# Register loads of the sorted tiles' rows and experts without the range check

## The chip, the cores and the metric

The kernel runs on one core of a Trainium2 chip. The metric is the device time of one execution in microseconds. Before the change three runs took 1420.84, 1421.16 and 1421.83 us, median 1421.16.

## The reference

Two blocks are computed for 32 batches of 100 tokens of width 256 (3200 tokens): a gated cross-attention and a gated mixture of experts. Cut to what matters:

```python
def xattn(h, ctx, mask, ...):            # h: layernorm(x), ctx: 32 x 1444 x 256, 16 heads of 16
    q, k, v = proj(h, Wq, bq), proj(ctx, Wk, bk), proj(ctx, Wv, bv)
    scores = clip(where(mask > 0.5, q @ k.T / 4, -1e4), -50, 50)
    delta = rs * ((softmax(scores) @ v) @ Wo.T + bo)
    return (delta - mean) / sqrt(var + 1e-5) * ln_gamma + ln_beta

def ffn(h, router_w, gate_w, up_w, down_w):   # h: layernorm(x), 8 experts, hidden width 176
    logits = h @ router_w.T
    expert = argmax(logits)                   # of the two best only the first is used
    weight = softmax(top2(logits))[0]
    return weight * ((silu(h @ gate_w[expert].T) * (h @ up_w[expert].T)) @ down_w[expert].T)

x = x + tanh(g_xattn) * xattn(layernorm(x), ctx, mask, ...)
x = x + tanh(g_ffn) * ffn(layernorm(x), ...)
```

So every token goes through one expert of eight, and which one is known only at run time.

## The kernel before, in words

The program is written by hand, engine by engine: each engine has its own block of code with explicit waits on counting semaphores, and the order of the instructions on an engine is the order of the code. Nothing is scheduled automatically.

**Attention, the first 1317 us.** The 32 batches run one after the other, 27 of them in a hardware loop. In each, TensorE projects keys and values, forms scores and weighs values; ScalarE takes the exponential, VectorE clips and splits operands. As soon as a batch's tokens have their attention output, VectorE chooses each token's expert and computes a slot for it, and GpSimd scatters the token's record (the row of 256 numbers, its norm factors, weight and token number) with an indirect DMA into the DRAM tensor `rec_d` (L622), in which every expert has a region of its own. So the records end up sorted by expert.

**The table.** When all are routed, VectorE works out a table `tab` of 2 x 32 integers (L1077 to L1085). For each of the `NJ` = 32 sorted tiles of 128 records it holds, in row 0, which row tile of `rec_d` to read, and in row 1, which expert's weights to use. The semaphore `tab_ready` tells that it is there.

**The sorted stage, the last 100 us.** For each tile j:
- SP (the sync engine) starts the DMA of the 128 records into `recs` (L503), at a row address held in a register. There are `NS` = 8 buffers, so from the ninth tile on it waits for tile j - 8 to be finished (`y_ready`, `dest_ready`).
- ScalarE normalises them (`xsn`, L1252). TensorE transposes (L1500), VectorE and ScalarE make a high and a low part (L1259, L1091), TensorE multiplies with the gate and up weights of the expert, picked by a register (L1285), ScalarE and VectorE form silu(gate) * up (L1265, L1099). TensorE transposes that (L1517), it is split again (L1271, L1104), and TensorE multiplies with the down weights (L1285). VectorE adds the residual (`y_out`, L1113).
- GpSimd computes the token numbers `dest` (L658) and scatters `y_out` into the output with an indirect DMA (L664).

TensorE works on four tiles at a time: in step t it transposes tile t, multiplies gate and up of tile t - 1, transposes the hidden of tile t - 2 and multiplies down of tile t - 3.

**The registers.** Both SP and TensorE read the table in two lots of `QUAD` = 16: before tile 0 and before tile 16. One call, `values_load_multi_w_load_instructions`, issues one `TENSOR_LOAD` that fills 16 registers of the engine from `tab`. It is at L497 for SP and at L1532 for TensorE. SP's first one stands behind four waits, the last of which is on the scatter of the last batch. TensorE's first one stands behind the wait on `tab_ready`, its second one between the down product of tile 12 and the transposes of tile 16. Both are executed by the engine's sequencer, in order with the instructions that it hands out.

Of the kernel before, what the change touches and what calls it, by code (L numbers as in the profile page):

```python
# [33 lines left out]
P = 128  # L34
B, S, T, D = 32, 100, 1444, 256
H, HD = 16, 16
E, I = 8, 176
# [48 lines left out]
ROWS = E * REGION * P  # L86
# [3 lines left out]
QUAD = 16  # L90


def build(nc, x, ctx_t, mask_t, g_xattn, g_ffn, wq, bq, wk, bk, wv, bv, wo, bo, gamma, beta, rs, router,
# [6 lines left out]
    def sb(stack, name, shape, dt=F32):  # L100
        return stack.enter_context(nc.sbuf_tensor(name, shape, dt))

    with top:
# [33 lines left out]
        tab = sb(top, "tab", [1, 2, NJ], I32)  # L137
# [274 lines left out]
        def _(sp):  # L412
# [35 lines left out]
            for j in range(G):  # L448
                for x_ in range(HR):
                    n, at = (G * x_ + j) * HD, j * RT + x_ * HD  # L450
# [44 lines left out]
            for j in range(NJ):  # L495
                if j % QUAD == 0:
                    _, rows = nc.values_load_multi_w_load_instructions(  # L497
                        tab[0:1, 0, j:j + QUAD], engines=[mybir.EngineType.SP], min_val=0, max_val=ROWS // P - 1)
                row = rows[j % QUAD]
                if j >= NS:  # L500
                    sp.wait_ge(y_ready, j - NS + 1)
                    sp.wait_ge(dest_ready, j - NS + 1)
                sp.dma_start(recs[:, j % NS], rec_d[bass.ds(row * P, P), :]).then_inc(rec_loaded[j % NS], 16)  # L503
# [775 lines left out]
        def _(pe):  # L1279
# [215 lines left out]
            def transpose_input(j):  # L1495
                pe.wait_ge(xsn_ready, j + 1)
                if j >= 2:
                    pe.wait_ge(xs_lo, j - 1)
                for kc in range(KC):
                    last = pe.transpose(xst_ps(j % 2)[:, kc * P:(kc + 1) * P], xsn[:, j % 2, kc * P:(kc + 1) * P],  # L1500
                                        ident[:])
                last.then_inc(xsn_transposed, 1)

            def gate_up(j, e):
                pe.wait_ge(xs_lo, j + 1)
                if j >= 2:
                    pe.wait_ge(act_ready, j - 1)
                parts(gu_ps(j % 2), lambda p, kc: xs_p[:, j % 2, p, kc],
                      lambda p, kc: w_gu[:, p, kc, bass.ds(e, 1)].rearrange("p o n -> p (o n)"), KC
                      ).then_inc(gu_done, 1)  # L1510

            def transpose_hidden(j):
                pe.wait_ge(act_ready, j + 1)
                if j >= 2:
                    pe.wait_ge(actt_lo, j - 1)
                for f in range(KC):
                    last = pe.transpose(actt_ps(j % 2)[:, f * P:(f + 1) * P], act[:, j % 2, f * P:(f + 1) * P],  # L1517
                                        ident[:])
                last.then_inc(act_transposed, 1)

            def down_proj(j, e):
                pe.wait_ge(actt_lo, j + 1)
                if j >= 2:
                    pe.wait_ge(y_ready, j - 1)
                parts(down_ps(j % 2), lambda p, f: actt_p[:, j % 2, p, f],
                      lambda p, f: (w_da, w_db)[f][:, p, bass.ds(e, 1)].rearrange("p o n -> p (o n)"), KC
                      ).then_inc(down_done, 1)
            expert = {}
            for t in range(NJ + 3):
                if t < NJ:  # L1530
                    if t % QUAD == 0:
                        _, found = nc.values_load_multi_w_load_instructions(  # L1532
                            tab[0:1, 1, t:t + QUAD], engines=[mybir.EngineType.PE], min_val=0, max_val=E - 1)
                        expert.update((t + q, v) for q, v in enumerate(found))
                    transpose_input(t)
                if 0 <= t - 1 < NJ:
                    gate_up(t - 1, expert[t - 1])
                if 0 <= t - 2 < NJ:
                    transpose_hidden(t - 2)
                if t - 3 >= 0:  # L1540
                    down_proj(t - 3, expert.pop(t - 3))
# [51 lines left out]
```

## Time and profile before

| | before |
|---|---|
| median of the timed runs | 1421.16 us (1420.84 to 1421.83) |
| profiled execution | 1420.11 us, of which the span of its instructions 1418.4 us |
| TensorE matmul busy | 1346.0 us (95%) |
| TensorE weight load busy | 1220.9 us (86%) |
| VectorE busy | 1165.7 us (82%) |
| ScalarE busy | 957.6 us (68%) |
| GpSimd busy | 436.1 us (31%) |
| mean granted TensorE clock | 0.978 of full speed |

The page divides the span into 40 equal slices of 35.5 us and gives each engine's busy share in tenths. TensorE shows 9 (90% or more) in nearly every slice but the first two and, near the end, 6, 5, 8 and 7. The last three slices are the sorted stage, and the one ahead of them is where the last batches are routed. The line PEclk shows full clock there but for the slices with 7, 6 and 8. In the chain of waits, "issue" is time in which an engine waited for nothing that the profile can name, and a q behind an engine's name (SPq, POOLq, PEldq) is its sequencer. Instructions of a sequencer, the register loads among them, are not counted as busy.

### The profile page before, as it was taken

Reading aid. Unit: us, or ns where it says so; the run is one execution under the profiler, and the core shown is the slowest. Engines: PE = TensorE matmul, PEld = TensorE weight load, DVE = VectorE, ACT = ScalarE, POOL = GpSimd, SP = SyncE. Lnnn points to the kernel's source line nnn. Section 1 sums busy time; section 2 is a strip of 40 time slices with the busy share of each in tenths; the row PEclk is TensorE's granted clock in tenths of the full one; section 3 lists DMA queues with packets and bytes.
Section 4 is the critical chain, followed back from the end, with each engine's and each line's share of the span. In section 5 each row is a group of like instructions: output and inputs, shape, how many; then the busy total and the mean of one; then the engine's idle time right before and its main releaser. Section 6 shows DMA issues by size and latency. Waiting matters only on the chain.

```text
span 1418.4 us, 64984 instructions
## 1 busy us (share of the span) xinstructions
PE 1346.0 (95%) x26488; PEld 1220.9 (86%) x26488; DVE 1165.7 (82%) x2401; ACT 957.6 (68%) x1046; POOL 436.1 (31%) x552
## 2 busy tenths in 40 slices
PE   4889999999999999999999999999999999996587
PEld 4778999998999999999999999999999999995586
DVE  7588888888888888888888888888888888886455
ACT  2466777777777777777777777777777777774454
POOL 3386233223322222222332222222222233211245
PEclk9999999999999999999999999999999999997698
DMA  6322222222222212222222222211222222210231
GB/s 185 130 81 83 78 68 78 78 65 77 78 67 77 71 47 75 75 78 67 78 78 64 78 78 67 78 59 56 78 75 70 74 78 71 71 41 5 65 97 61
DMA packets 72609, 105.46 MB, mean 74 GB/s; under 512 B 7463, under 2 KB 52882, under 8 KB 72563
## 3 DMA queue, kind: packets, MB, share of 16 engines
q1 hardware_dynamic: 67682, 97.79, 22.9%
q0 software_dynamic: 3584, 6.62, 1.5%
q8 instruction: 33, 0.54, 0.2%
q10 hardware_dynamic: 1296, 0.41, 0.1%
q14 instruction: 14, 0.11, 0.0%
HBM read 64.10 MB, written 41.60 MB: 75 GB/s over the span
## 4 chain that ended last, share of the span: by engine, by line
PE 89%; DVE 4%; DMA 2%; SPq 1%; issue 1%; ACT 1%; POOL 1%; POOLq 0%; ACTq 0%; DVEq 0%
PE ps L1285 44%; PE ps L1358 21%; PE ps L1379 19%; PE ps L1405 2%; DVE ex L808 1%; ACT ex L1187 1%; PE ps L1394 1%; DMA at_raw<-ctx_t 1%; PE ps L1500 1%; DMA mask_i<-mask_t 1%; PE ps L1517 1%; DVE hs L702 0%; PE ps L1388 0%; DVE hst_p L708 0%; PE ps L1400 0%
## 5 line engine op out<-in xcount | busy, mean ns | idle before, releaser
L1187 ACT ACTIVATE ex<-ps,m_bias,m_scale 120x1600 f32<-120x1600 f32 (+1 forms) x384 | 648.2, 1688 | 167.2 <-PE ps L1358 164.7
L808 DVE TENSOR_SCALAR ex<-ex 120x1600 f32<-120x1600 f32 (+1 forms) x384 | 389.3, 1014 | 108.0 <-ACT ex L1187 108.0
L1358 PE MATMUL ps<-qbd,kt_p 32*120 32x200 f32 (+1 forms) x9216 | 340.4, 278 | 6.5 <-ACT ex L1187 5.9
L1358 PEld LDWEIGHTS ps<-qbd,kt_p 32*120 32x120 f32 (+1 forms) x9216 | 273.9, 179 | 76.7 <-ACT ex L1187 35.5
L1285 PE MATMUL ps<-wv_p,at_p 128*120 128x256 f32 (+1 forms) x2304 | 323.5, 290 | 5.1 <-DVE kt_p L769 4.7
L1285 PEld LDWEIGHTS ps<-wv_p,at_p 128*120 128x120 f32 (+1 forms) x2304 | 285.3, 183 | 23.4 <-DVE kt_p L769 9.9
L1285 PE MATMUL ps<-at_p,wk_p 128*128 128x362 f32 x1536 | 304.4, 340 | 0.0
L1285 PEld LDWEIGHTS ps<-at_p,wk_p 128*128 128x128 f32 x1536 | 249.6, 189 | 13.1
L622 POOL DMA_INDIRECT rec_d<-rec,slot_u x32 | 46.5, 1453 | 673.8 <-DVE slot_u L939 622.4
L1379 PE MATMUL ps<-ex,v_pair 120*17 120x100 f32 x8192 | 199.7, 249 | 0.0
L1379 PEld LDWEIGHTS ps<-ex,v_pair 120*17 120x17 f32 x8192 | 180.0, 98 | 0.6 <-issue 0.4
L761 DVE TENSOR_TENSOR at_p<-at_raw,at_p 128x722 fp32r<-128x722 f32 x126 | 129.0, 1024 | 5.4 <-ACT at_p L1175 5.4
L1160 ACT ACTIVATE kt_p<-ps,bk_sb 128x362 fp32r<-128x362 f32 x128 | 72.1, 563 | 75.0 <-PE ps L1285 75.0
L1168 ACT COPY v_last<-ps 121x256 f32<-121x256 f32 x128 | 47.8, 374 | 107.3 <-PE ps L1285 107.3
L1379 PE MATMUL ps<-ex,v_last 121*17 121x100 f32 x4096 | 113.5, 251 | 2.1 <-DVE ex L808 2.1
L1175 ACT CAST at_p<-at_raw 128x722 fp32r<-128x722 f32 x126 | 98.7, 783 | 5.6 <-DMA at_raw<-ctx_t 5.6
L790 DVE COPY v_pair<-ps 120x512 f32<-120x512 f32 x128 | 87.3, 682 | 15.2 <-PE ps L1285 13.6
L1379 PEld LDWEIGHTS ps<-ex,v_last 121*17 121x17 f32 x4096 | 83.4, 97 | 15.3 <-DVE ex L808 2.3
L769 DVE SCALAR_TENSOR_TENSOR kt_p<-ps,bk_sb,kt_p 128x362 fp32r<-128x362 f32 x128 | 76.2, 595 | 4.5
L767 DVE TENSOR_SCALAR kt_p<-ps,bk_sb 128x362 fp32r<-128x362 f32 x128 | 74.3, 580 | 2.4 <-PE ps L1285 2.2
L775 DVE SCALAR_TENSOR_TENSOR kt_p<-ps,bk_sb,kt_p 128x362 fp32r<-128x362 f32 x128 | 75.4, 589 | 0.4 <-ACT kt_p L1160 0.4
L543 POOL TENSOR_TENSOR qst<-qc,head_mask 128x200 fp32r<-128x200 f32 x64 | 61.6, 963 | 16.2 <-DVE qbd L782 16.2
(166 smaller groups left out, 1294.3 us busy)
## 6 DMA issues: line engine op xcount, KB each, us to landing
at_raw<-ctx_t SPq DMA_DIRECT2D x128, 361.0 KB, 3.0
rec_d<-zeros SPq DMA_DIRECT2D x32, 1040.0 KB, 5.8
recs<-rec_d SPq DMA_DIRECT2D x32, 130.0 KB, 2.1
x_all<-x SPq DMA_DIRECT2D x5, 640.0 KB, 10.7
x_in<-x SPq DMA_DIRECT2D x32, 100.0 KB
w_gu<-w_ffn SPq DMA_DIRECT2D x8, 352.0 KB, 5.5
rec_d<-rec,slot_u POOLq DMA_INDIRECT x32, 2.9
out<-y_out,dest POOLq DMA_INDIRECT x32, 2.5
```

Source lines behind the costliest of these rows:

```text
L761: dve.tensor_tensor(at_p[:, s, 1, :, 0:CHUNK], at_raw[:], at_p[:, s, 0, :, 0:CHUNK].bitcast(F32), ALU.subtract).then_inc(at_lo, 1)
L767: dve.tensor_scalar(hi, kps(0), bk_sb[:, 0:1], None, ALU.add).then_inc(k_hi0, 1)
L769: dve.scalar_tensor_tensor(out=lo, in0=kps(0), scalar=bk_sb[:, 0:1], in1=hi.bitcast(F32), op0=ALU.add, op1=ALU.subtract).then_inc(k_ready, 1)
L775: dve.scalar_tensor_tensor(out=lo, in0=kps(1), scalar=bk_sb[:, 1:2], in1=hi.bitcast(F32), op0=ALU.add, op1=ALU.subtract).then_inc(k_ready, 1)
L790: dve.tensor_copy(v_pair[0:n, c % 2, :, :, 0:HD], ps[0:n, 0, 0:2 * D].rearrange("p (t h d) -> p t h d", t=2, h=H)).then_inc(v_pair_ready, 1)
L808: dve.tensor_scalar(e, e, EXP_LO, EXP_HI, ALU.max, ALU.min).then_inc(clipped, 1)
L1160: ac.activation(kt_p[:, 0, c % 2, 1], kps(1), ACT.Identity, bias=bk_sb[:, 1:2]).then_inc(k_hi1, 1)
L1175: ac.copy(at_p[:, s, 0, :, 0:CHUNK], at_raw[:]).then_inc(at_hi, 1)
L1187: ac.activation(ex[0:n, u % NE], sps[0:n], ACT.Exp, bias=column(m_bias, n, t, g), scale=column(m_scale, n, t, g)).then_inc(exped, 1)
L1285: last = pe.matmul(dst, lhs(a, k), rhs(b, k), start=q == 0, stop=q == len(todo) - 1)
L1358: last = pe.matmul(sps[0:n, i, m * HR * S:(m + 1) * HR * S], kt_p[rows, x_, c % 2, m, o:o + n], qbd[rows, y, m].rearrange("p h s -> p (h s ...
L1379: last = pe.matmul(ctx_ps(half)[32 * j:32 * j + VW, s * S:(s + 1) * S], vals, ex[0:n, u % NE, i, col:col + S], start=u % HALF == 0 and s = ...
```

## The change

Both calls get the argument `skip_runtime_bounds_check_because`. [...] The load itself stays, and so does everything else. The values are in range by construction: an expert is a sum of seven comparisons, and a row tile a count within a region.

```diff
                     _, rows = nc.values_load_multi_w_load_instructions(
-                        tab[0:1, 0, j:j + QUAD], engines=[mybir.EngineType.SP], min_val=0, max_val=ROWS // P - 1)
+                        tab[0:1, 0, j:j + QUAD], engines=[mybir.EngineType.SP], min_val=0, max_val=ROWS // P - 1,
+                        skip_runtime_bounds_check_because="a row tile is a count of at most 31 within a region")
...
                         _, found = nc.values_load_multi_w_load_instructions(
-                            tab[0:1, 1, t:t + QUAD], engines=[mybir.EngineType.PE], min_val=0, max_val=E - 1)
+                            tab[0:1, 1, t:t + QUAD], engines=[mybir.EngineType.PE], min_val=0, max_val=E - 1,
+                            skip_runtime_bounds_check_because="an expert is a sum of seven comparisons")
```

On SP, where the sorted stage begins, this stands in the program before (an ISA is an instruction of the sequencer; 32 of them are the 16 pairs):

```order
L436 DMA x_in<-x 100x256 [waits x1_ready]
L497 TENSOR_LOAD tab [waits tab_ready,scattered,clipped,pv_done]
L497 ISA x32
L503 ISA
L503 DMA recs<-rec_d 128x260
L503 ISA
L503 DMA recs<-rec_d 128x260
```

And after, where the lines behind the first edit have moved by one:

```order
L436 DMA x_in<-x 100x256 [waits x1_ready]
L497 TENSOR_LOAD tab [waits tab_ready,scattered,clipped,pv_done]
L504 ISA
L504 DMA recs<-rec_d 128x260
L504 ISA
L504 DMA recs<-rec_d 128x260
```

The first DMA of records now follows the load directly. The same 32 rows go at SP's second load, ahead of tile 16.

On TensorE, between the down product of tile 12 and the transposes of tile 16, before:

```order
L1285 MATMUL ps<-w_db,actt_p 128x256
L1285 REGISTER_ALU
L1285 MATMUL ps<-w_db,actt_p 128x256 x2
L1532 TENSOR_LOAD tab
L1532 ISA x32
L1500 MATMUL ps<-ident,xsn 128x128 [waits xs_lo,xsn_ready]
```

After:

```order
L1286 MATMUL ps<-w_db,actt_p 128x256
L1286 REGISTER_ALU
L1286 MATMUL ps<-w_db,actt_p 128x256 x2
L1533 TENSOR_LOAD tab
L1501 MATMUL ps<-ident,xsn 128x128 [waits xs_lo,xsn_ready]
```

Here too only the 32 sequencer instructions are gone, and as many at TensorE's first load, ahead of tile 0. On VectorE, ScalarE and GpSimd no instruction and no wait changes.

## Rows read from the trace of the kernel before

**Rows 1.** The page, first part: busy time, share of the span, instructions.
```profile
PE 1346.0 (95%) x26488; PEld 1220.9 (86%) x26488; DVE 1165.7 (82%) x2401; ACT 957.6 (68%) x1046; POOL 436.1 (31%) x552
```

**Rows 2.** Busy time by stretch: start:end, length, engines, granted clock, DMA share, GB/s.
```profile
20.00:1240.00 1220.00, 1201.89 (x24697) 1087.63 (x24699) 1043.14 (x2052) 864.30 (x867) 372.57 (x446) 1.00 0.25 74
...
1380.00:1400.00 20.00, 20.00 (x155) 19.80 (x154) 14.58 (x39) 13.61 (x39) 12.51 (x19) 1.00 0.34 104
```

**Rows 3.** The chain that ended last, from 1290 us: start, length, what.
```profile
1320.45 1.18 SPq L497
...
1325.91 2.04 DMA recs<-rec_d
1327.97 0.61 ACT xsn L1252
...
1362.65 4.84 issue
1367.49 0.66 PE ps L1500 x2
```

**Rows 4.** The same chain in finer pieces, 1316 to 1330 us.
```profile
1321.66 0.17 SPq L497
...
1325.74 0.06 SPq L503
```

**Rows 5.** Line L1532, 1362 to 1368 us: durations in ns min/median/max, first and last start.
```profile
L1532 PEldq FUSED_REGOPS  x16: 146/146/151, 1362.7 to 1367.0; - x16
L1532 PEldq SEQ_ASSERT  x16: 18/18/18, 1362.9 to 1367.2; - x16
L1532 PEldq TENSOR_LOAD <-tab x1: 1294/1294/1294, 1361.2 to 1361.2; - x1
```

**Rows 6.** TensorE in the sorted stage, order of time: start, length, operation.
```profile
1356.17 0.38 PE L1500 MATMUL ps<-ident,xsn 128*128 128x128 f32 x2
...
1360.38 0.38 PE L1500 MATMUL ps<-ident,xsn 128*128 128x128 f32 x2
...
1374.05 0.38 PE L1500 MATMUL ps<-ident,xsn 128*128 128x128 f32 x2
```

**Rows 7.** Busy time by short stretches around the clock's changes, columns as in rows 2.
```profile
1334.00:1335.00 1.00, 1.00 (x6) 0.93 (x5) 0.22 (x1) 0.31 (x2) 0.00 (x0) 0.52 0.00 0
1335.00:1336.00 1.00, 1.00 (x9) 1.00 (x8) 0.67 (x2) 1.00 (x4) 0.00 (x0) 1.00 0.00 0
...
1365.00:1367.40 2.40, 0.00 (x0) 0.00 (x0) 0.00 (x0) 0.00 (x0) 0.68 (x2) 0.64 0.28 91
...
1373.00:1374.00 1.00, 1.00 (x10) 0.98 (x9) 0.33 (x2) 0.59 (x2) 1.00 (x1) 1.00 0.49 130
```

**Rows 8.** GpSimd's scatters of tiles 0, 12, 13, 14 and 31, order of time.
```profile
1338.79 1.09 POOL L664 DMA_INDIRECT out<-y_out,dest  x1 [10.51 <-DVE y_out L1113]
...
1364.38 1.06 POOL L664 DMA_INDIRECT out<-y_out,dest  x1 [0.80 <-POOL dest L658]
...
1373.00 1.06 POOL L664 DMA_INDIRECT out<-y_out,dest  x1 [7.29 <-DVE y_out L1113]
...
1375.62 1.06 POOL L664 DMA_INDIRECT out<-y_out,dest  x1 [1.29 <-DVE y_out L1113]
...
1411.77 1.06 POOL L664 DMA_INDIRECT out<-y_out,dest  x1 [0.80 <-POOL dest L658]
```

**Rows 9.** VectorE's last step of tiles 0, 12 and 31, order of time.
```profile
1337.40 0.48 DVE L1113 SCALAR_TENSOR_TENSOR y_out<-ps,recs 128x256 f32<-128x256 f32 x1
...
1362.72 0.47 DVE L1113 SCALAR_TENSOR_TENSOR y_out<-ps,recs 128x256 f32<-128x256 f32 x1
...
1408.05 0.48 DVE L1113 SCALAR_TENSOR_TENSOR y_out<-ps,recs 128x256 f32<-128x256 f32 x1 [0.51 <-PE ps L1285]
```

**Rows 10.** ScalarE: the table load, and the normalising of tile 16.
```profile
1331.89 1.28 ACT L1265 ACT_TABLE_LOAD   x1
...
1361.08 0.60 ACT L1252 ACTIVATE xsn<-recs 128x256 f32<-128x256 f32 x1
```

**Rows 11.** Line L1532 over the whole span, columns as in rows 5.
```profile
L1532 PEldq FUSED_REGOPS  x32: 146/146/165, 1321.7 to 1367.0; - x32
```

## The prediction

> **What bounds the kernel now.** I read the page first. TensorE is busy for 95% of the span [rows 1], and in the long attention stretch for 1201.9 of 1220 us [rows 2]. The reader should see that nothing outside TensorE can matter there. The edits stand behind that stretch, so the second view is the table of stretches for the last 100 us: the sorted stage has TensorE full at 20.00 of 20 us in its second half [rows 2], with a hole somewhere in between.
>
> The third view is the chain of waits from 1290 us on. Two of its pieces belong to the edited lines. At 1320.45 the chain is on SP's sequencer at L497, and it stays there until the first DMA of records starts at 1325.91; nothing else in the program runs then, because every tile needs its records [rows 3, 4]. At 1362.65 it shows 4.84 us of "issue" on TensorE, ahead of the transposes of tile 16 [rows 3]. "Issue" is unnamed time, so the fourth view is line L1532 in that window: one load of 1.29 us from 1361.2, then 16 compares and 16 asserts from 1362.7 to 1367.2 [rows 5]. They fill the hole.
>
> The last view is GpSimd in order of time. Its scatter of tile 0 starts at 1338.79, that of tile 12 at 1364.38, which is (1364.38 - 1338.79) / 12 = 2.13 us a tile; from tile 14 to tile 31 it is (1411.77 - 1375.62) / 17 = 2.126 us. Between them only tiles 13 and 14 waited for VectorE [rows 8]. TensorE goes at (1360.38 - 1356.17) / 2 = 2.105 us a tile [rows 6]. So GpSimd is the slower of the two by a hair. The last `y_out` is ready at 1408.05 + 0.48 = 1408.53, but its scatter starts only at 1411.77 [rows 8, 9]: 3.24 us later, where the scatter of tile 0 followed its `y_out` after 1338.79 - 1337.88 = 0.91. GpSimd's own chain sets the end, and TensorE is some 2.3 us ahead of it.
>
> **The change, part by part.**
>
> *SP's first load.* The first compare starts at 1321.66, the first instruction of the DMA's line at 1325.74 [rows 4]. That is 4.08 us for 16 pairs, 0.255 us each. All of it is on the path: the load ended behind the last record's landing, ScalarE's normalising starts right as the first records land, 1325.91 + 2.04 = 1327.95 against 1327.97 [rows 3]. The load stays at 1.18 us. ScalarE and TensorE have nothing else to do then. Term: -4.0, for the first register may still cost a wait that the compare now hides.
>
> *TensorE's first load.* Its checks begin at 1321.7 [rows 11], and at the 0.287 us a pair of the second lot ((1367.0 - 1362.7) / 15, [rows 5]) they last until 1321.7 + 16 x 0.287 = 1326.3. Before, that is hidden, since the normalised tile comes only at 1328.6. After the change the tile would come at 1324.5, so the checks would be late by 1.8 us if they stayed. They go too. Term: 0, and it protects the term above.
>
> *TensorE's second load.* The load runs from 1361.2 to 1362.5, while TensorE still works on what it was handed before, until 1362.65 [rows 3, 5]. So the load itself is already hidden, and the checks are what is seen. In the trace the transposes start 0.3 us behind the last assert (1367.2 to 1367.49, [rows 3, 5]). The same step behind the load gives 1362.5 + 0.3 = 1362.8: a gap of about 0.2 us where 4.84 stood. TensorE gains 4.6 us here.
>
> *The clock.* During the hole the granted clock falls to the lower level, 1.2 GHz: the mean is 0.64 between 1365.0 and 1367.4, and full again between 1373 and 1374 [rows 7]. So the first tiles behind the hole run slowly: from the transposes of tile 16 at 1367.49 to those of tile 18 at 1374.05 it takes 6.56 us, where two tiles at 2.4 GHz take 4.21 [rows 3, 6]. Without the hole 2.35 us more come back. TensorE's path is shorter by 4.6 + 2.35 = 7.0 us here.
>
> *What GpSimd makes of it.* Its scatter of tile 12 starts at 1364.38. At its own pace tile 31 would start 19 x 2.126 = 40.4 us later, at 1404.8, instead of at 1411.77 [rows 8]. That is 7.0 us less. Does TensorE keep ahead of it? `y_out` of tile 13 would begin at 1362.72 + 2.11 + 0.2 = 1365.0 [rows 9] and be done at 1365.5; with the 0.91 of tile 0 its scatter can start at 1366.4, and GpSimd is free for it at 1364.38 + 2.126 = 1366.5. It just keeps ahead, with 0.1 us to spare (0.3 without the gap). So GpSimd's path gives 7.0 too. At the end, `y_out` of tile 31 comes 4.0 + 7.0 us earlier and GpSimd as well, so the tail of 6.6 us behind the last scatter moves as it is.
>
> *SP's second load.* It lies beside the running tiles; tile 16 was normalised at 1361.08, in step with its neighbours [rows 10], and gets its records some 4 us earlier now. Term: 0. No cover is lost, since nothing was covered by these checks but SP's wait for tile 8.
>
> Sum: -4.0 - 7.0 = -11.0 us. The bounds: for SP's part -4.1 (the whole 4.08) and, if the register's first use waits for a further load time, -4.1 + 1.2 = -2.9. For the second part, -7.0 as the best, and -3.7 as worked out in the first rival. One thing more moves the first part. Before, TensorE starts at 1328.6 at 1.2 GHz and gets 2.4 GHz at 1335.0 [rows 7]. Its work now starts 4 us earlier, and the rise need not move by exactly that. If it comes earlier against the work, at most 1 us is gained, since ScalarE's table load until 1333.17 [rows 10] holds silu of tile 0 anyway. If it comes a tile later, that tile costs what one cost behind the hole, (6.56 - 4.21) = 2.35 us for two, mostly in the first: up to +1.8. I take 0 and keep -1.0 and +1.8.
>
> [...] The trace shows 16 registers filled in 1.29 us [rows 5]. [...]
>
> **The rivals.**
>
> *The load takes the place of the checks, and the clock still falls.* If TensorE's sequencer doesn't run ahead any more, the whole load of 1.3 us stands in the open and the clock's 2.35 us are paid again. GpSimd hides 0.3 of it: 1.3 + 2.35 - 0.3 = 3.3 us less gain, -7.7, so 1413.4 us. For it: GpSimd has no more cover than 0.3 us. Against it: the load overlapped fully in the trace, and in front of it nothing changes.
>
> *The clock rises later in the first tiles.* Then GpSimd's first scatter is late by 1.8, and as it sets the pace everything is: -9.2, or 1412.0. [...] Against it: TensorE's first burst comes in the same shape.
>
> *The checks cost nothing that comes back.* If what the first records really waited for were a register value that arrives 4 us behind the load, both gaps would stay: 1421. Against it: the compares that read these registers ran back to back, at 146 ns with a first of 165 [rows 11].
>
> *Slower.* The attention loop lies before the edits, but a program with 128 fewer instructions on two sequencers is laid out anew, and the allotment of registers may change. If each of 30 batches lost more than (11.0 + 2.8) / 30 = 0.46 us of its 41 us (1.1%) in fetching or register work, the kernel would be slower; at 1 us each, 1421.2 - 11 + 30 = 1440. For it: TensorE has 18 us of idle time in 1220 [rows 2] and no slack to hide it. Against it: the instructions up to the first load are the same, row by row.
>
> **How the numbers follow.** The sum is made against the profiled execution, 1420.11 us (span 1418.4): 1409.1. That execution lies 1.05 us below the median of the runs, 1421.16; against the median it is 1410.1, which I predict. Chances: the forecast 0.72, with a range of its own from 1408.6 to 1412 (the clock's bounds and half a microsecond of scatter between runs); the open load and the clock 0.12; the later clock 0.08; nothing comes back 0.04; slower 0.04. The range from 1408.0 to 1413.5 takes in the first two rivals. A change can be told from none here from about 0.2% on, 2.8 us; that gives 0.92 for faster, 0.04 for the same and 0.04 for slower.
>
> **What would show it.** In the profile of the changed kernel the first DMA of records starts within 0.3 us of the end of SP's load; the 4.84 us of issue are gone or under 0.4; the clock stays full from the first rise to the end of the products; and every scatter of GpSimd from the second on waits for its own `dest` alone, at 2.13 us a tile, with some 66.0 us from the first to the last against 72.98. I am wrong if a scatter in the middle waits for `y_out` again, if the clock falls after tile 12, or if the span before 1320 us changes.

## The result, and the profile after

| | before | after |
|---|---|---|
| median of six runs each | 1421.49 us (1420.84 to 1422.66) | 1410.88 us (1409.69 to 1411.91) |
| ratio of the runs | | 0.9923, 95% interval 0.9912 to 0.9933 |
| profiled execution, its span | 1420.11, 1418.4 us | 1410.82, 1408.6 us |

The kernel is 0.77% faster, 10.6 us. The forecast was 11.0 us less and 1410.1 us.

The span splits at five events that both traces show (before: [rows 3, 8] and the first transposes at 1328.63):

| stretch | before | after | difference |
|---|---|---|---|
| start to SP's first load | 1320.45 | 1321.33 | +0.88 |
| to the first DMA of records | 5.46 | 1.37 | -4.09 |
| to the first transposes | 2.72 | 2.76 | +0.04 |
| to the scatter of tile 0 | 10.16 | 10.54 | +0.38 |
| to the scatter of tile 31 | 72.98 | 65.99 | -6.99 |
| to the end | 6.63 | 6.61 | -0.02 |

The page of after, its first part (busy us, share, instructions; before: [rows 1]):

```profile
span 1408.6 us, 64856 instructions
PE 1343.6 (95%) x26488; PEld 1219.0 (87%) x26488; DVE 1163.6 (83%) x2401; ACT 957.4 (68%) x1046; POOL 435.4 (31%) x552
```

Line L1533 of after, TensorE's load (durations in ns, first and last start):

```profile
L1533 PEldq TENSOR_LOAD <-tab x2: 1278/1282/1287, 1321.2 to 1358.5; - x2
```

Of this line's three rows [rows 5] one is left. What has gone, here and at L497, is for each register one `FUSED_REGOPS`, median 146 ns on TensorE's sequencer, and one `SEQ_ASSERT`, 18 ns: the compare, the assert and, together, the pair of the prediction. What the two do with the register's value, and what would follow on one out of range, no run shows. It is 128 instructions fewer in all. None of them is in the busy times: PE and PEld count 26488 as before, and while the checks ran, from 1365.0 to 1367.4, both show 0.00 us busy [rows 5, 7]. The chain that ended last (start, length, what):

```profile
1321.33 1.18 SPq L497
...
1322.70 2.08 DMA recs<-rec_d
...
1359.19 0.71 PE ps L1286 x6
1359.91 0.03 issue
1359.94 0.41 PE ps L1501 x2
```

SP's load is followed by the DMA of records within 0.2 us of its end, 1322.51, where 4.3 us lay between them [rows 3, 4]. And the 4.84 us of issue ahead of tile 16 have become 0.03.

TensorE's clock after, columns as in [rows 2]:

```profile
1334.00:1357.00 23.00, 23.00 (x176) 22.76 (x175) 16.67 (x44) 15.84 (x44) 12.98 (x20) 1.00 0.38 112
1357.00:1363.00 6.00, 5.97 (x45) 5.70 (x45) 4.14 (x12) 3.85 (x12) 3.88 (x6) 1.00 0.37 104
1363.00:1398.00 35.00, 34.97 (x264) 34.13 (x262) 24.72 (x65) 21.98 (x61) 20.97 (x33) 1.00 0.33 97
```

The granted clock is 1.00 through all three. The profiles give it as a share of full speed alone: what the prediction and the expectations call 2.4 GHz and 1.2 GHz is read as 1.00 and 0.50, and no run shows it in GHz. In order of time, GpSimd's scatters of tiles 0, 12, 13 and 31 and VectorE's last `y_out`:

```profile
1336.00 1.09 POOL L665 DMA_INDIRECT out<-y_out,dest  x1 [10.88 <-DVE y_out L1114]
...
1361.60 1.07 POOL L665 DMA_INDIRECT out<-y_out,dest  x1 [0.80 <-POOL dest L659]
1363.72 1.06 POOL L665 DMA_INDIRECT out<-y_out,dest  x1 [0.80 <-POOL dest L659]
...
1398.27 0.48 DVE L1114 SCALAR_TENSOR_TENSOR y_out<-ps,recs 128x256 f32<-128x256 f32 x1 [0.52 <-PE ps L1286]
...
1401.99 1.06 POOL L665 DMA_INDIRECT out<-y_out,dest  x1 [0.80 <-POOL dest L659]
```

The profile puts the wait of every scatter but the first down to `dest`, GpSimd's own work (how far such a bracket can be trusted, the run with the token numbers ahead shows); the pace is (1401.99 - 1336.00) / 31 = 2.13 us. The last one starts 3.24 us behind the end of its `y_out`, as before [rows 8, 9]. Most of this distance arises in the last three tiles: the scatter of tile 28 starts 1.00 us behind its `y_out`, then `y_out` comes at 1.90, 1.24 and 1.00 us a tile, while GpSimd keeps its 2.13.

### The profile page after: what moved, and what is told of

Same layout as the page of the kernel before. It is cut to its first block, busy times and chain, and to the rows that moved or that the text cites. A ratio compares the mean times of both kernels' runs of the same rounds, so it can differ in the third digit from the quotient of the medians.

```text
span 1408.6 us, 64856 instructions
## 1 busy us (share of the span) xinstructions
PE 1343.6 (95%) x26488; PEld 1219.0 (87%) x26488; DVE 1163.6 (83%) x2401; ACT 957.4 (68%) x1046; POOL 435.4 (31%) x552
## 4 chain that ended last, share of the span: by engine, by line
PE 91%; DVE 4%; DMA 2%; SPq 1%; ACT 1%; issue 1%; POOL 1%; POOLq 0%; ACTq 0%; DVEq 0%
PE ps L1286 45%; PE ps L1359 22%; PE ps L1380 19%; PE ps L1406 2%; DVE ex L809 1%; PE ps L1395 1%; PE ps L1501 1%; DMA at_raw<-ctx_t 1%; ACT ex L1188 1%; DMA mask_i<-mask_t 1%; PE ps L1518 1%; DVE hst_p L709 0%; PE ps L1389 0%; SPq L425 0%; PE ps L1401 0%
```

## The experiments

All are compared with the kernel before, timed on the same chip beside them. "SP's load to the end" is read in the profile; it is 97.9 us before and 87.3 us after the change, and leaves out the attention stretch, whose end moves by some 2 us between profiles of kernels that are equal up to there (SP's first load starts at 1320.3 to 1322.4). The edits are shown against the changed kernel, but for the last experiment's.

**One half alone: only SP's checks go.** TensorE's call is as before.

```diff
-                            tab[0:1, 1, t:t + QUAD], ..., max_val=E - 1, skip_runtime_bounds_check_because=...)
+                            tab[0:1, 1, t:t + QUAD], ..., max_val=E - 1)
```

> Only SP's loads lose their checks; TensorE keeps both of its own. My theory (the terms are not additive): TensorE's checks ahead of tile 0 end some 6.0 us behind its load's start, so the first transposes start about 6.3 us after the start of SP's load, against 8.2 before and 4.1 with the whole change: a gain of 1.9 us, not 4.0. The hole ahead of tile 16 stays at 4.84 us, scatter 0 to scatter 31 stays at 73.0 us. Time 1419.3 us against 1421.3. Rival (TensorE's first checks hide behind something else, so the terms add): gain 4.0, time 1417.3.

Measured: 1419.11 us against 1420.52, ratio 0.9989 (0.9980 to 0.9999). SP's load to the end 95.5 us, 2.4 less than before. Scatter 0 to 31 is 72.97. Line L1533 from 1321 to 1330 us, and below it TensorE's first transposes, from the order of time:

```profile
L1533 PEldq FUSED_REGOPS  x16: 146/146/165, 1323.4 to 1327.7; - x16
L1533 PEldq SEQ_ASSERT  x16: 18/18/28, 1323.6 to 1327.9; - x16
L1533 PEldq TENSOR_LOAD <-tab x1: 1287/1287/1287, 1322.0 to 1322.0; - x1
```
```profile
1327.99 0.69 PE L1501 MATMUL ps<-ident,xsn 128*128 128x128 f32 x2 [10.59 <-issue]
```

The transposes start right behind the last assert and wait for "issue", no more for ScalarE. They come 5.9 us behind SP's load (1322.12), against 8.2 before and 4.1 after. So the terms are not additive: SP's 4.1 us are worth only 2.3 while TensorE's own checks stand. The medians differ by 1.4 us, with 0.1 to 2.8 by the interval, which leaves the rival's 4.0 out.

**The other half alone: only TensorE's checks go.**

```diff
-                        tab[0:1, 0, j:j + QUAD], ..., max_val=ROWS // P - 1, skip_runtime_bounds_check_because=...)
+                        tab[0:1, 0, j:j + QUAD], ..., max_val=ROWS // P - 1)
```

> Only TensorE's loads lose their checks; SP keeps its own. My theory: the first DMA of records still starts 5.46 us after the start of SP's load, the hole ahead of tile 16 shrinks to 0.2 us with the clock held at 2.4 GHz, and scatter 0 to scatter 31 takes 66.0 us instead of 73.0. SP's second lot of checks, which ended just in time for tile 16, stays hidden. Time 1414.3 us against 1421.3, a gain of 7.0. Rival (SP's second checks now deliver tile 16 late, as TensorE no longer waits): a gap of about 0.1 to 0.3 us at tile 16 more, and GpSimd's scatter 13 waits for y_out; gain 6.7 or less.

Measured: 1413.62 us against 1420.52, ratio 0.9956 (0.9939 to 0.9973), 6.9 less. Scatter 0 to 31 is 66.11. But the rival's mechanism is there as well. ScalarE, normalising tiles 15 and 16:

```profile
1358.90 0.60 ACT L1252 ACTIVATE xsn<-recs 128x256 f32<-128x256 f32 x1
1361.31 0.60 ACT L1252 ACTIVATE xsn<-recs 128x256 f32<-128x256 f32 x1 [0.20 <-DMA recs<-rec_d]
```

SP's second lot of checks ends at 1358.5, and tile 16's records land 0.2 us late, so the theory that these checks stay hidden was wrong by that much. It costs next to nothing, 66.11 against 65.99 with the whole change: TensorE's own load ahead of tile 16 ends only at 1362.5, when the tile, normalised at 1361.91, has long been there. It shows how thin the cover of SP's checks was.

**All but TensorE's checks ahead of tile 0.**

```diff
+                            skip_runtime_bounds_check_because="..." if t else None)
```

> The whole change but for TensorE's checks ahead of tile 0, which stay. My theory: these were free before and now cost 1.8 to 2.0 us, since the records come 4 us earlier: the first transposes start 6.3 us after the start of SP's load, scatter 0 to 31 takes 66.0 us. Time 1412.8 us, 1.9 above the changed kernel's 1410.9. Rival (hidden as before): 1410.9.

Measured: 1412.27 us against 1420.52, ratio 0.9943 (0.9927 to 0.9960). SP's load to the end 89.4 us, 2.1 more than with the whole change; the first transposes come 5.9 us behind the load instead of 4.1. Checks that the kernel before hid completely cost 1.8 us once what hid them is gone. Of the other 0.3 us, 0.26 lie between scatter 0 and 31 (66.25), where the gap ahead of tile 16 is 0.15 us in the chain instead of 0.03.

**What sets the end: token numbers one tile ahead on GpSimd.**

```diff
+            find_token(0)
             for j in range(NJ):
-                find_token(j)
+                if j + 1 < NJ:
+                    find_token(j + 1)
                 store(j)
```

> The whole change, and on GpSimd the token numbers of tile j + 1 are computed ahead of the scatter of tile j, so no scatter waits for a result computed just before it. It asks whether GpSimd's chain sets the end and what its 0.80 us ahead of each scatter are. Theory A (they are the wait for the result of dest): the pace falls from 2.13 to about 1.4 us where y_out is there, every scatter follows its y_out by 0.9 us, the last one too, instead of 3.2; 2.3 us less than the changed kernel, 1408.6. Theory B (they belong to the start of the indirect DMA itself, whatever stands ahead of it): pace 2.13 us, no change, 1410.9.

Measured: 1408.15 us against 1420.52, ratio 0.9911 (0.9894 to 0.9927). SP's load to the end 85.3 us, 1.9 less than with the change alone. The last scatters on GpSimd, and between them the last computing of a token number:

```profile
1395.98 1.06 POOL L665 DMA_INDIRECT out<-y_out,dest  x1 [0.79 <-POOL dest L659]
...
1397.88 1.06 POOL L665 DMA_INDIRECT out<-y_out,dest  x1 [0.57 <-POOL dest L659]
1398.97 0.23 POOL L659 TENSOR_SCALAR dest<-recs 128x1 uint32<-128x1 f32 x1
1399.38 1.06 POOL L665 DMA_INDIRECT out<-y_out,dest  x1 [0.17 <-DVE y_out L1116]
1400.74 0.97 POOL L665 DMA_INDIRECT out<-y_out,dest  x1 [0.31 <-issue]
```

The pace in the middle is TensorE's 2.11, and at the very end, where `y_out` comes faster, it goes down to 1.36. The scatter at 1399.38 starts 0.18 us after a `dest` instruction ends, one whose result it doesn't need. So theory A holds in the main: most of the 0.80 us ahead of each scatter was the wait for a result computed just before, and GpSimd's chain did set the end. The last scatter still comes 1.49 us behind its `y_out`, not 0.9, as the last two can't follow `y_out` at 1.24 and 1.00 us a tile. The wait named in the brackets is the engine's previous instruction and can't be read as a need: here 0.79 us behind `dest` stands where the scatter, 0.86 behind its `y_out`, in truth waited for `y_out`.

**How long a hole the clock bears: lots of 8, and one lot of checks back ahead of tile 16.**

```diff
-QUAD = 16
+QUAD = 8
...
+                            skip_runtime_bounds_check_because=None if t == 16 else "...")
```

> The whole change with the table read in lots of 8 instead of 16 (four loads on each engine), and one lot of 8 checks put back on TensorE, ahead of tile 16. It asks from what hole on the clock falls, and how the cost grows. My theory: the hole is half as long, 8 x 0.287 + 0.2 = 2.5 us. If the clock stays at 2.4 GHz, scatter 0 to 31 takes 66.0 + 2.3 - 0.3 = 68.0 us; if it falls as behind the hole of 4.84, 2.35 us more, 70.3. I hold the first for likelier. Rival: the cost isn't the checks in line but the switch from a load to a use of its registers; then the hole is 4.8 us whatever the number.

Measured: 1412.40 us against 1421.88, ratio 0.9937 (0.9920 to 0.9954). The chain at the hole, and below it three stretches around it (columns as in [rows 2]):

```profile
1357.89 0.71 PE ps L1286 x6
1358.61 1.64 issue
1360.25 0.41 PE ps L1501 x2
```
```profile
1358.00:1360.00 2.00, 0.60 (x6) 0.40 (x4) 1.09 (x3) 0.30 (x2) 1.29 (x2) 1.00 0.31 83
1360.00:1362.00 2.00, 1.75 (x8) 1.62 (x9) 0.42 (x1) 0.87 (x2) 1.29 (x2) 0.79 0.29 85
1362.00:1364.00 2.00, 2.00 (x11) 1.97 (x10) 0.78 (x3) 0.69 (x2) 0.00 (x0) 0.50 0.16 55
```

Two errors. The hole is 1.64 us, not 2.5, since the load of 8 is shorter too (0.60 us) and more of the checks fits into TensorE's run of handed-out work (they start at 1357.8, and it runs dry at 1358.61). And the clock falls all the same: the mean of 0.79 over the 2 us from 1360 puts the fall at 1361.2, and TensorE had started again at 1360.25. Scatter 0 to 31 takes 69.22, not 68.0: 3.2 us for a hole of 1.6. The `y_out` of tiles 13 and 14 come 5.30 and 2.51 us behind the one before, 3.6 us more than two tiles at 2.11. The hole is 1.6 of that and the slower clock about 2.0; GpSimd's cover took off 0.4.

**The same once more.**

> The same kernel as hole8 once more, for one profile: there the hole was 1.64 us, not 2.5, and the clock fell all the same. It asks whether that is the rule for this hole. [...] If it falls again, 69.2.

One run: 1412.31 us. Hole 1.78 us, granted clock again 0.50 from 1362 to 1364, scatter 0 to 31 69.26. In two profiles of two the clock fell; that it would stay full in another, two can't exclude.

**Lots of 8, no checks.**

> The whole change with the table read in lots of 8 instead of 16: what a load costs in registers, and how many small gaps TensorE bears. Theory A (a load costs about the same whatever it fills): SP's first load stays at 1.18 us and nothing is gained; TensorE has three gaps of 0.2 instead of one, of which GpSimd hides 0.3 and passes on 0.3: 1411.2. Theory B (a part of it is per register): the first load takes about 0.75 us and the gain is 0.4: 1410.8. [...]

Measured: 1410.34 us against 1421.88, ratio 0.9920 (0.9903 to 0.9936). SP's load line, the first two of four, and TensorE's four:

```profile
L497 SPq TENSOR_LOAD <-tab x2: 530/630/731, 1322.4 to 1327.4; - x2
...
L1533 PEldq TENSOR_LOAD <-tab x4: 589/688/863, 1322.4 to 1375.3; - x4
```

The first load takes 0.73 us instead of 1.18: theory B, 0.056 us a register over a fixed part. TensorE's loads are so short that no gap is left: `y_out` never comes more than 2.12 us behind the one before. And yet scatter 0 to 31 takes 66.11 us, no less than with the change: TensorE's gap at tile 16 costs the change nothing, GpSimd sets the pace. The time is 0.5 us under the change's, which the runs can't tell apart.

**SP's first load ahead of its wait on the scatter.**

```diff
-            sp.wait_ge(scattered, 16 * B)
             for j in range(NJ):
...
+                if j == 0:
+                    sp.wait_ge(scattered, 16 * B)
                 row = rows[j % QUAD]
```

> The whole change, and SP's first load ahead of its wait on the last scatter, behind the wait on the table alone. The table was there at 1320.07 and the scatter landed at 1320.37 in the profile of before, so the load overlaps by at most 0.3 us: first DMA of records 0.2 to 0.3 us earlier against the last scatter's landing. Time 1410.6. Rival (the load is handed out only when the last scatter has landed anyway): no change.

Measured: 1410.20 us against 1421.88, ratio 0.9923 (0.9906 to 0.9939). From the start of the last scatter of records to the first DMA it takes 1322.61 - 1318.68 = 3.93 us, where the changed kernel takes 1322.70 - 1318.49 = 4.21: the expected 0.28, seen in the trace, too small for the runs.

**All three together, in lots of 8.** The token numbers move to VectorE, ahead of its step for the low part:

```diff
             def input_lo(j):
+                find_token(j)          # the same operation, now dve.tensor_scalar, with its wait on the records
                 dve.wait_ge(xs_hi, j + 1)
...
             for j in range(NJ):
-                find_token(j)
                 store(j)
```

> The whole change, the table in lots of 8, SP's first load ahead of its wait on the scatter, and the token numbers computed on VectorE instead of GpSimd, so that GpSimd only scatters. My theory: TensorE sets the pace of the sorted stage (2.11 us a tile) and the last scatter follows its y_out by 0.9 us, 0.6 less than with the token numbers computed ahead on GpSimd; VectorE has room (14.6 busy of 20 us). From the start of SP's load to the end 84.3 us against 87.3 for the changed kernel and 85.3 with the numbers ahead; time 1407.4. Rival (VectorE's step of about 0.1 to 0.2 us a tile delays TensorE, which waits for its low parts): pace 2.2 us a tile, 3 us lost, 1410.

Measured: 1407.62 us against 1421.88, ratio 0.9902 (0.9885 to 0.9918). VectorE's extra 0.14 us a tile cost no pace. SP's load to the end is 83.8 us, where 84.3 were expected. The last scatter stays 1.2 us behind its `y_out` instead of 0.9: three scatters in a row at their fastest, 1.28 us, against 1.0 for `y_out`.

**The same in lots of 4.**

> As the kernel with lots of 8, SP's load ahead of the wait on the scatter and the token numbers on VectorE, but with lots of 4. By the loads of 16 and 8 registers (1.18 and 0.74 us ahead of tile 0) a register costs 0.055 us, so SP's first load takes 0.52 us, 0.2 less; of this the wait on the scatter lets through at most 0.1 to 0.2. On TensorE eight loads, all hidden. Time 1407.5, no measurable difference to lots of 8 (1407.6). Rival (more loads disturb TensorE's run ahead): a gap at some tiles, 1408.5.

Measured: 1406.64 us against 1420.79, ratio 0.9900 (0.9884 to 0.9917): the same as in lots of 8 within the intervals. SP's first load is 0.51 us. TensorE from 1334 to 1394 (columns as in [rows 2]), and below it the last three scatters:

```profile
1334.00:1394.00 60.00, 60.00 (x457) 59.33 (x455) 44.17 (x141) 40.43 (x112) 27.66 (x29) 1.00 0.36 110
```
```profile
1395.53 0.97 POOL L661 DMA_INDIRECT out<-y_out,dest  x1 [0.92 <-DVE y_out L1115]
1396.81 0.98 POOL L661 DMA_INDIRECT out<-y_out,dest  x1 [0.30 <-issue]
1398.10 0.97 POOL L661 DMA_INDIRECT out<-y_out,dest  x1 [0.30 <-issue]
```

TensorE has no idle time in 60 us. These two versions are the fastest of the study, some 14 us under the kernel before.

**The checks kept, in lots of 4.** The kernel before with one number changed.

```diff
-QUAD = 16
+QUAD = 4
```

> The kernel before, all checks kept, but with the table read in lots of 4 (eight loads on each engine). It asks whether the checks cost by their number or by their place. My theory: TensorE's sequencer is some 1.4 us ahead of TensorE, and a lot of 4 costs it about 0.5 us of load and 4 x 0.287 = 1.15 us of checks, so at most 0.3 us stay visible at each load, the clock never falls, and GpSimd hides the first 0.3; SP pays 0.5 + 4 x 0.255 = 1.5 us instead of 5.3 ahead of the first records. Nearly the whole gain without taking a check away: scatter 0 to 31 66 to 68 us, time 1411 to 1413. Rival (each load with checks costs a gap of its own, 7 x 1 us, and the clock falls in one of them): 1418 or more.

Measured: 1414.95 us against 1420.79, ratio 0.9958 (0.9941 to 0.9974): between the two theories. The gaps in the chain:

```profile
1335.03 0.93 issue
1344.71 0.22 issue
1353.70 0.33 issue
1362.79 0.45 issue
1371.99 0.30 issue
1380.99 0.24 issue
1390.02 0.32 issue
```

The clock around the longest gap, and from there to the end of the products:

```profile
1335.00:1336.00 1.00, 0.07 (x2) 0.07 (x2) 0.57 (x2) 0.00 (x0) 0.00 (x0) 1.00 0.00 0
...
1340.00:1404.00 64.00, 61.37 (x449) 58.76 (x447) 42.90 (x113) 38.72 (x107) 37.34 (x58) 1.00 0.33 99
```

The clock stays full, as expected, in the gap of 0.93 us too. Six gaps are small, 0.22 to 0.45 us where at most 0.3 were expected. The first is not: TensorE's load ahead of tile 4 starts at 1334.3, 0.7 us before TensorE runs dry, where the one ahead of tile 8 starts 1.4 us before. But scatter 0 to 31 takes 70.39 us, 4.4 more than with the change. I had GpSimd hide 0.3 us in all; its cover grows by only 0.02 us a tile, 0.08 in four tiles, so nearly each gap passes through. And a gap delays more than itself: at the one of 0.45, `y_out` of tile 13 comes 2.84 us behind that of tile 12 instead of 2.12.

## Why the prediction was right, point by point

**What bounds the end.** GpSimd's chain of `dest` and scatter, not TensorE: read from 3.24 us between the last `y_out` and its scatter. Two runs show it. Token numbers computed ahead on GpSimd, and nothing else, take 1.9 us off; and in lots of 8 without checks, where TensorE has no gap at all, scatter 0 to 31 takes as long as with the change (66.11 and 65.99). The prediction didn't say where TensorE's lead of 2.3 us comes from: it arises in the last three tiles, and up to tile 28 GpSimd is only 0.02 us a tile slower.

**SP's first load, -4.0.** Measured -4.09. The doubt that the first register's use might wait was unfounded: the DMA follows the load after 0.2 us.

**TensorE's first load, 0 and protecting the term above.** Shown by both kernels that keep these checks: first transposes 5.9 us behind SP's load, 1.8 later than with the change, as the prediction had it. The expectations of the two runs had 6.3.

**TensorE's second load, a gap of 0.2 left.** TensorE shows 0.03 in the chain, and its weight load stood idle for 0.21. `y_out` of tile 13 still came 0.3 us late (1362.39, 2.42 behind that of tile 12), and GpSimd's cover was just enough: scatter 13 kept the pace of 2.12. It started 0.85 us behind its `y_out`, and 0.85 is the least that any scatter shows in these traces. So the 0.1 us to spare of the prediction were not there, and that nothing came through is in part luck: with TensorE's first checks kept, `y_out` of tile 13 comes 2.56 us behind that of tile 12, and scatter 13 is 0.15 late.

**The clock, 2.35 back.** It never fell behind tile 12. The run with half of the checks shows that this was no foregone matter: a hole of 1.64 us is enough, and a third of the hole costs 3.2 of the 7.0 us. The first rival (the load in the open, and the clock's fall) named the right danger; it didn't occur because the load stayed hidden.

**GpSimd, 66.0 us from scatter 0 to 31.** Measured 65.99.

**The first tiles.** I took 0 with -1.0 and +1.8 for the clock's rise. It was +0.38. From the first transposes to scatter 0 the profiles of the study show 9.50 to 10.63 us, and the rise, read in steps of 0.2 us, comes 4.9 to 7.3 us behind the first transposes. Put in order of the rise, the stretch grows in all 13 profiles without an exception, among them 4.9 with 9.50, 5.2 with 9.66, 6.2 with 10.11, 6.3 with 10.16 (before), 7.1 with 10.54 (after) and 7.3 with 10.63. That is (10.63 - 9.50) / (7.3 - 4.9) = 0.47 us for each us that the rise comes later. So the rise, 0.8 us later against the work than before, explains the +0.38. The steps for after, columns as in [rows 2]:

```profile
1332.40:1332.60 0.20, 0.20 (x2) 0.20 (x2) 0.06 (x1) 0.18 (x1) 0.00 (x0) 0.51 0.00 0
1332.60:1332.80 0.20, 0.20 (x2) 0.20 (x2) 0.19 (x1) 0.17 (x1) 0.00 (x0) 1.00 0.00 0
```

The bounds were wider than what came, -0.66 to +0.47 against before; a rise one tile later would cost about 1.0 us by this price, an estimate, not 1.8. That I took 0 is no merit: the prediction had no way to tell which side it would fall. Against the work the rise does vary: in the profile of before it came 6.3 us behind the first transposes, and 5.0 us behind those of tile 16 (a mean of 0.74 from 1372 to 1373 puts it at 1372.5). The 4.9 to 7.3 us of the 13 profiles are from 12 kernels. One kernel was profiled twice, the one with the hole: the rise came 5.5 and 6.0 us behind, the stretch took 9.75 and 9.98. How far one kernel can vary by this stays open.

**The sum.** -11.0 forecast, -10.7 in the profile from SP's load to the end, -10.6 between the medians. The span itself fell by 9.8, as the attention stretch of this one execution ended 0.88 later. The edits don't touch it: other kernels of the study, equal up to there, end it from 0.2 us earlier to 2.0 us later than the profile of before.

**The other rivals.** That nothing comes back is excluded. That the loop grows slower by code laid out anew did not happen: no run of the changed kernel is above 1411.91.

## What to carry to other kernels

A check on a register is sequencer time, some 0.25 to 0.29 us each, and costs where an engine's handed-out work runs dry or where the next thing started is a DMA that all wait for; look for "issue" in the chain and ask the line's own row what fills it. Price what a hole does to TensorE's clock with the hole, and count the cover that hides an instruction again after each removal: checks that were free cost 1.8 us as soon as the records came earlier. If the last engine in the chain does small work between its long operations, put that one item ahead or on an engine with room.

## What the runs showed of the hardware

- A load of 4, 8 and 16 registers from on-chip memory took 0.51, 0.73 and 1.18 us on SP when first done, so about 0.056 us a register and 0.28 fixed; later ones were faster (0.30, 0.52, 0.99).
- The granted clock fell to 0.50 of full speed with holes of 1.64 and 1.78 us, in both profiles of that kernel, and was still at 1.00 when TensorE started again. One gap of 0.93 us and repeated ones of up to 0.45 us did not make it fall.
- In 13 profiles the rise of the clock came 4.9 to 7.3 us behind the first transposes of the sorted stage, and each us later cost about 0.47 us up to the first scatter.
- GpSimd's indirect DMA of a tile can follow another at 1.28 us; with a result of GpSimd's own needed just ahead of it, at 2.13.
